# The last group of a two-layer kernel: a buffer for each unit, logits first, five pair jobs laid among the units

## The chip, the core and the metric

The kernel runs on one core of a Trainium2 chip. Its engines each work through their own queue of instructions in order and wait for one another on semaphores: TensorE (PE, matrix products into PSUM banks), VectorE (DVE), ScalarE (ACT), GpSimd (POOL, which also issues the indirect DMAs here) and SyncE (SP, which issues DMAs). The metric is the device time of one execution in microseconds (us).

## The reference

The input is 8 sequences of 256 tokens with 256 channels (2048 rows). Two layers follow, each `x + attention(xn) + experts(xn)` with `xn = layernorm(x)`.

- Layer 0: a scan with four decays behind one 256x256 product, and eight gated experts (`silu(gate) * up`, then `down`), all of them computed for every token and summed by router weights.
- Layer 1 attention: `r = sigmoid(x Wr)`, `k = x Wk`, `v = x Wv`; `state = cumsum(k v / scale) * scale`; `out = r * state` is normalised over a whole sequence (mean and variance of 256 tokens by 256 channels) and multiplied by `Wo`.
- Layer 1 experts: `logits = x gate_w`, the best two of eight experts per token, gates by a softmax of their two logits, and the sum of the two experts' 256x256 products with their biases.

All products are done in three passes of split operands (high and low parts), so each is three times as many matmuls as it looks.

## The kernel before

The rows go through in four groups of 512 (two sequences, four tiles of 128 rows). In each group PE computes layer 0 expert by expert; layer 1 of group g runs beside layer 0 of group g+1.

Layer 1's experts are computed sparsely for the first three groups: each token's normalised row is scattered by expert into a table in HBM (two copies of each token, for its two experts), and in the last group the table is read back in 31 pieces of 128 rows. Two pieces make a **unit** (16 units, the last has one piece). One unit goes through `unit_transpose(u)` on PE, `unit_high(u)` on ACT and `unit_low(u)` on DVE (the two parts of the transposed piece), `unit_product(u)` on PE (by the piece's own expert), `unit_out(u)` on ACT (PSUM to SBUF, into `made`), and `return_rows(u)` on POOL: two indirect DMAs that scatter the finished rows to their tokens' places in HBM (`returned`). `made` is a ring of eight buffers; `unit_out(u)` for u of 8 and more waits until the rows of unit u-8 are stored.

For the last group itself layer 1's experts are dense: 16 **pair jobs** (`expert_pair`, four pairs of experts by four tiles), each six matmuls of 512 columns on PE and two multiply-adds on DVE (`pair_add`). Six PSUM banks serve the jobs in turn.

Order of the last group's tail, from the end of layer 0 on:

- PE: units 4 to 8, the transposes of y; `project_rkv_half` (r, k, v of one sequence) with units 9 and 10 between the halves; the router's products (`logits`), unit 11, `router_end` (a transpose of the logits), units 12 to 15; then the 16 pair jobs with the products for the sequence moments (`moments`) after jobs 2 and 5 and the transposes of the gates after job 4; then `project_o`.
- DVE: the lower parts of the units with the two attention halves (start, scan, end) between them; then the gates (`gates_start`, `gates_end`, `spread_gates`), the 16 `pair_add`, with `moments_middle` after job 1 and `moments_end` after job 4; the result.
- ACT: the high parts and outputs of the units; `logits_out` after unit 9's output, `tanh_gap` (for the gates) after the last unit; then, when `moments_end` is done (`gain_ready`), `att_norm` and `att_high`, the gates' copy, and the DMAs that store the group's rows.
- POOL: `return_rows` of all units in order, a wait for all of them to be stored, three `join` DMAs that add the returned rows to the earlier groups' sums, `att_low(LAST)` (which waits for `att_high`), and six `add_fetched` (second copies of the rows). SP fetches the second copies, waits for each `add_fetched` and stores its rows.

PE waits that matter: `unit_product(u)` for `unit_lo` of u and for the output of unit u-2; `router_end` for ACT's copies; `project_o` for `att_low`, `gain_ready` and the gates' copy.

## Time and profile before

| | us |
|---|---|
| median of 3 runs (435.53 to 435.96) | 435.84 |
| span of the profiled execution, first to last instruction | 432.4 |
| median less span: what lies around it | 3.4 |
| PE busy | 418.7 (97%) |
| DVE busy | 345.3 (80%) |
| ACT busy | 183.5 (42%) |
| POOL busy | 171.1 (40%) |

The profile gives no own time of the profiled execution beyond its span. Engines overlap, so the busy times don't add up. A matmul's row shows when it starts and a modelled end; matmuls overlap by their pipeline, so what a group takes is read from start to start. The granted TensorE clock was full (1.000) over the whole span.

### The profile page before, as it was taken

Reading aid. Unit: us, or ns where it says so; the run is one execution under the profiler, and the core shown is the slowest. Engines: PE = TensorE matmul, PEld = TensorE weight load, DVE = VectorE, ACT = ScalarE, POOL = GpSimd, SP = SyncE. Lnnn points to the kernel's source line nnn. Section 1 sums busy time; section 2 is a strip of 40 time slices with the busy share of each in tenths; the row PEclk is TensorE's granted clock in tenths of the full one; section 3 lists DMA queues with packets and bytes.
Section 4 is the critical chain, followed back from the end, with each engine's and each line's share of the span. In section 5 each row is a group of like instructions: output and inputs, shape, how many; then the busy total and the mean of one; then the engine's idle time right before and its main releaser. Section 6 shows DMA issues by size and latency. Waiting matters only on the chain.

```text
span 432.4 us, 7453 instructions
## 1 busy us (share of the span) xinstructions
PE 418.7 (97%) x2488; PEld 364.5 (84%) x2488; DVE 345.3 (80%) x1087; ACT 183.5 (42%) x361; POOL 171.1 (40%) x200
## 2 busy tenths in 40 slices
PE   7999999999999999999999999999999999889797
PEld 5788888978898989878899988788899889878686
DVE  6799998898997678889967689899876757365795
ACT  4845554442363446432634253425252443324130
POOL 1556469631055103410347425101520255617465
PEclk9999999999999999999999999999999999999999
DMA  8992799920011210000111200000205645312297
GB/s 274 399 324 89 235 299 289 294 82 2 1 49 50 99 50 2 0 0 2 37 62 52 96 2 1 2 0 14 86 2 156 192 129 157 127 36 87 74 246 240
DMA packets 30373, 46.87 MB, mean 108 GB/s; under 512 B 2696, under 2 KB 24480, under 8 KB 29824
## 3 DMA queue, kind: packets, MB, share of 16 engines
q1 hardware_dynamic: 25984, 35.75, 26.7%
q0 software_dynamic: 3360, 9.85, 7.8%
q10 hardware_dynamic: 992, 0.81, 0.6%
q8 instruction: 20, 0.33, 0.3%
q14 instruction: 17, 0.14, 0.1%
HBM read 22.74 MB, written 23.65 MB: 107 GB/s over the span
## 4 chain that ended last, share of the span: by engine, by line
PE 82%; DVE 9%; issue 2%; another core or an unknown queue 2%; ACT 2%; DMA 1%; POOL 1%; SPq 0%; DVEq 0%; ACTq 0%; POOLq 0%
PE D L710 24%; PE G L710 21%; PE U L710 21%; PE M L710 9%; PE D L741 1%; DVE mid_lo L1372 1%; DMA gu_factors<-lora_gu 1%; DVE mid L1495 1%; DVE rows L1509 1%; PE M L858 1%; PE M L733 1%; DVE carry_gain L1733 1%; PE M L833 1%; POOL rows L572 1%
## 5 line engine op out<-in xcount | busy, mean ns | idle before, releaser
L710 PE MATMUL D<-w_hi,mid_hi 128*128 128x256 f32 x260 | 74.1, 285 | 0.2 <-DVE rows L1509 0.2
L710 PE MATMUL D<-w_hi,mid_lo 128*128 128x256 f32 x260 | 73.6, 283 | 0.0
L710 PE MATMUL D<-w_lo,mid_hi 128*128 128x256 f32 x260 | 73.5, 283 | 0.0
L1112 ACT ACTIVATE mid<-G 128x512 f32<-128x512 f32 x64 | 37.8, 594 | 72.5 <-PE G L710 41.3
L1495 DVE TENSOR_TENSOR mid<-mid,U 128x512 f32<-128x512 f32 x64 | 42.7, 683 | 22.3 <-ACT mid L1112 10.5
L553 POOL TENSOR_TENSOR w_lo<-w_raw,w_hi 128x512 fp32r<-128x512 f32 x35 | 50.4, 1469 | 22.8 <-ACT w_hi L1081 12.1
L1509 DVE SCALAR_TENSOR_TENSOR rows<-D,weight,rows 128x256 f32<-128x256 f32 x128 | 54.0, 476 | 6.8 <-PE D L710 4.5
L1081 ACT ACTIVATE mid_hi<-mid 128x512 fp32r<-128x512 f32 x64 | 39.8, 631 | 38.4 <-DVE mid L1495 36.7
L1372 DVE TENSOR_TENSOR mid_lo<-mid,mid_hi 128x512 fp32r<-128x512 f32 x64 | 48.8, 782 | 4.9 <-ACT mid_hi L1081 3.3
L710 PEld LDWEIGHTS D<-w_hi,mid_hi 128*128 128x128 f32 x260 | 49.8, 191 | 1.7 <-issue 0.9
L710 PE MATMUL G<-xT_hi,w_hi 128*128 128x512 f32 x126 | 50.4, 400 | 0.3 <-POOL w_lo L553 0.3
L710 PEld LDWEIGHTS D<-w_lo,mid_hi 128*128 128x128 f32 x260 | 49.8, 192 | 0.7
L710 PEld LDWEIGHTS D<-w_hi,mid_lo 128*128 128x128 f32 x260 | 49.8, 191 | 0.0
L710 PE MATMUL U<-xT_hi,w_hi 128*128 128x512 f32 x126 | 49.4, 392 | 0.1
L710 PE MATMUL G<-xT_lo,w_hi 128*128 128x512 f32 x126 | 49.3, 392 | 0.0
L710 PE MATMUL G<-xT_hi,w_lo 128*128 128x512 f32 x126 | 49.1, 390 | 0.0
L710 PE MATMUL U<-xT_hi,w_lo 128*128 128x512 f32 x126 | 49.1, 390 | 0.0
L710 PE MATMUL U<-xT_lo,w_hi 128*128 128x512 f32 x126 | 49.0, 389 | 0.0
L637 POOL DMA_INDIRECT sorted_rows<-weighted,slots x24 | 25.2, 1052 | 54.2 <-ACT weighted L1198 48.1
L594 POOL TENSOR_TENSOR scan_part<-scan_part,gamma 128x256 f32<-128x256 f32 x16 | 11.3, 740 | 59.6 <-ACT scan_part L1142 59.6
L710 PEld LDWEIGHTS U<-xT_hi,w_hi 128*128 128x128 f32 x126 | 23.7, 188 | 5.4 <-issue 0.5
L710 PEld LDWEIGHTS G<-xT_hi,w_lo 128*128 128x128 f32 x126 | 23.7, 188 | 5.2
(369 smaller groups left out, 955.8 us busy)
## 6 DMA issues: line engine op xcount, KB each, us to landing
sorted_rows<-weighted SPq DMA_DIRECT2D x8, 1542.0 KB, 18.0
stage<-sorted_rows SPq DMA_DIRECT2D x31, 128.5 KB, 2.1
w_raw<-weights SPq DMA_DIRECT2D x2, 1280.0 KB, 14.8
w_raw<-weights SPq DMA_DIRECT2D x2, 1024.0 KB, 23.1
rows<-x SPq DMA_DIRECT2D x7, 256.0 KB, 3.0
w_raw<-weights SPq DMA_DIRECT2D x2, 768.0 KB, 9.1
part<-rows SPq DMA_DIRECT2D x12, 128.0 KB, 2.1
sums_gate<-part SPq DMA_DIRECT2D x3, 512.0 KB, 6.8
```

The costliest lines, as they stand in the source:

```text
L553: nc.gpsimd.tensor_tensor(flat, w_raw[:, n, :], w_hi[:, n, :, :].rearrange("p k d -> p (k d)").bitcast(F32), ALU.subtract).then_inc(pool_l ...
L572: ins = nc.gpsimd.tensor_tensor(rows[0][:, t, :], rows[0][:, t, :], beta[:, :], ALU.add)
L594: nc.gpsimd.tensor_tensor(scan_part[:, t, :], scan_part[:, t, :], gamma[:, :], ALU.mult)\
L637: nc.gpsimd.indirect_dma_start(sorted_rows[:, :], bass.IndirectOffsetOnAxis(slots[:, q, j:j + 1], 0), weighted[j][:, t, :], None).then_inc ...
L710: ins = nc.tensor.matmul(out_ap, a, b, start=(first and n == 0), stop=(last and n == 3 * len(pairs) - 1))
L733: ins = nc.tensor.transpose(MT[k][:, t * P:(t + 1) * P], ln[:, t, k * P:(k + 1) * P], ident[:, :])
L741: ins = nc.tensor.matmul(bank[0:2 * E, :], routers[:, layer, k, :, :].rearrange("p a e -> p (a e)"), part[:, k, :], start=n == 0, stop=n = ...
L1081: return nc.scalar.activation(o, i, ACT.Copy)
L1112: nc.scalar.activation(mid[:, c, :], GU[2 * c][:, :], ACT.Silu).then_inc(silu_ready, 1)
L1372: return v.tensor_tensor(o, i, hi.bitcast(F32), ALU.subtract)
L1495: v.tensor_tensor(mid[:, c, :], mid[:, c, :], GU[2 * c + 1][:, :], ALU.mult)\
L1509: ins = v.scalar_tensor_tensor(rows[g % 2][:, t, :], DN[t // 2][:, (t % 2) * D:(t % 2 + 1) * D], weight0[:, t, ORDER[e]:ORDER[e] + 1], row ...
```

## The change

- `made` gets 16 buffers instead of a ring of 8, one for each unit, in places of weights that are spent by then; the waits of `unit_out` for the ring go, and `made_stored` becomes one semaphore that is waited for at the end.
- The router's products come before `project_rkv_half(g, 0)`, `router_end` between its k and v, into the bank M0 instead of U0; PE waits for `logit1_read` before `unit_transpose(10)`. ACT copies the logits right after unit 8's output, and `tanh_gap` follows `tanh_r_half(g, 0)`, ahead of unit 9's high part. DVE does `gates_start` ahead of `unit_low(9)` and `gates_end` between the starts of the two attention halves.
- Pair jobs 0 to 3 are laid ahead of units 12 to 15, job 4 ahead of the last unit's product. DVE adds jobs 0, 1 and 2 between units 12 and 15. The scans and ends of the attention halves come later in DVE's order, among units 10 to 14.
- Jobs use four banks instead of six: job j waits for the add of job j-4 (before: of j-6).
- In the jobs that are left, `moments(g, 0)`, `transpose_gates` and `moments(g, 1)` come after jobs 6, 7 and 9 (before: 2, 4 and 5), `moments_middle` and `moments_end` on DVE after the adds of jobs 5 and 8 (before: 1 and 4).

Its core:

```diff
-                for n in ("down4", "down5", "gate6", "up6", "down6", "gate7", "up7", "down7")]
+                for n in ("down4", "down5", "gate6", "up6", "down6", "gate7", "up7", "down7",
+                          "mix", "gate0", "up0", "down0", "gate1", "up1", "down1")]
+        made.append(over("made_low_mix", w_lo_at, "mix", D, 2)[:, :].rearrange("p (i d) -> p i d", i=2))
...
             def project_rkv_half(g, h):
                 for name, bank in (("r", GU[2 * h]), ("k", GU[2 * h + 1]), ("v", DN[h])):
+                    if name == "v" and h == 0:
+                        router_end(M0, 1, g)
...
             def expert_pair(g, job):
-                bank = (GU + MT)[job % 6]
+                bank = GU[job % 4]
-                elif job > 5:
-                    pe.wait_ge(y_added, job - 5)
+                else:
+                    pe.wait_ge(y_added, job - 3)
...
                     pe.wait_ge(yT_lo_ready, at(g, KC, KC))
+                    logits(g)
                     project_rkv_half(g, 0)
                     unit_transpose(9)
                     project_rkv_half(g, 1)
+                    pe.wait_ge(logit1_read, at(g, 1, 1))
                     unit_transpose(10)
                     unit_product(9, owners)
-                    pe.wait_ge(k_used, at(g, KC, 1))
-                    logits(g)
                     unit(11, owners)
-                    router_end(U0, 1, g)
                     for u in range(12, UNITS):
+                        expert_pair(g, u - 12)
                         unit(u, owners)
+                    expert_pair(g, 4)
                     unit_product(UNITS - 1, owners)
-                    for job in range(JOBS):
+                    for job in range(5, JOBS):
                         expert_pair(g, job)
-                        if job == 2:
+                        if job == 6:
                             pe.wait_ge(unit_evicted, UNITS)
                             moments(g, 0)
-                        if job == 4:
+                        if job == 7:
                             transpose_gates(g)
-                        if job == 5:
+                        if job == 9:
                             moments(g, 1)
...
             def unit_out(u):
                 act.wait_ge(unit_ps, u + 1)
-                if u >= RINGS:
-                    act.wait_ge(made_stored[u % RINGS], stored_by(u, u % RINGS))
...
                     unit_out(8)
+                    logits_out(g, 1)
                     tanh_r_half(g, 0)
+                    tanh_gap(g)
                     unit_high(9)
...
                     y_low(g)
+                    gates_start(g)
+                    unit_low(9)
                     attention_half_start(g, 0)
-                    attention_half_scan(g, 0)
-                    unit_low(9)
-                    attention_half_end(g, 0)
+                    gates_end(g)
                     attention_half_start(g, 1)
                     unit_low(10)
+                    attention_half_scan(g, 0)
                     unit_low(11)
+                    attention_half_end(g, 0)
+                    unit_low(12)
                     attention_half_scan(g, 1)
-                    unit_low(12)
+                    pair_add(g, 0)
+                    unit_low(13)
                     attention_half_end(g, 1)
-                    for u in range(13, UNITS):
-                        unit_low(u)
+                    pair_add(g, 1)
+                    unit_low(14)
                     moments_start(g)
-                    gates_start(g)
-                    gates_end(g)
+                    pair_add(g, 2)
+                    unit_low(15)
                     spread_gates(g)
-                    for job in range(JOBS):
+                    for job in range(3, JOBS):
                         pair_add(g, job)
-                        if job == 1:
+                        if job == 5:
                             moments_middle(g)
-                        if job == 4:
+                        if job == 8:
                             moments_end(g)
```

## Rows read from the trace of the kernel before

**Rows 1.** The page's first line.

```profile
span 432.4 us, 7453 instructions
```

**Rows 2.** Busy time in one window: stretch, length, then PE, PEld, DVE, ACT, POOL.

```profile
374.44:426.29 51.85, 46.66 (x287) 40.47 (x286) 33.17 (x105) 14.29 (x29) 29.30 (x29) 1.00 0.44 127
```

**Rows 3.** Timeline of PE: start, us, instruction, idle time before it.

```profile
402.73 0.38 PE L710 MATMUL D<-w_hi 128*128 x1 [2.64 <-ACT made_up L1081]
```

**Rows 4.** Timelines of PE, ACT and DVE, 375 to 383.

```profile
375.76 0.28 PE L710 MATMUL G<-yT_hi,w_lo 128*128 128x256 f32 x1
...
377.20 0.28 PE L710 MATMUL U<-yT_hi,w_lo 128*128 128x256 f32 x1
...
380.12 0.60 ACT L1186 ACTIVATE r_half<-G 128x512 f32<-128x512 f32 x1 [2.98 <-PE D L710]
...
382.33 0.69 DVE L1518 TENSOR_TENSOR ln<-U,carry_gain 128x512 f32<-128x512 f32 x1 [8.76 <-remote]
```

**Rows 5.** Timeline of POOL, 370 to 390.

```profile
370.87 0.97 POOL L646 DMA_INDIRECT returned<-made_gate,w_raw  x1 [2.16 <-ACT made_gate L1081]
...
379.79 0.97 POOL L646 DMA_INDIRECT returned<-made_down,w_raw  x1 [0.30 <-issue]
389.35 0.97 POOL L646 DMA_INDIRECT returned<-made_down,w_raw  x1 [8.59 <-ACT made_down L1081]
```

**Rows 6.** Timelines of ACT and PE: the logits' copies and transpose.

```profile
388.93 1.10 ACT L1081 ACTIVATE weighted<-U 16x128 f32<-16x128 f32 x4 [0.33 <-PE U L741]
...
391.10 0.27 PE L747 MATMUL U<-ident,weighted 128*128 128x128 f32 x1
```

**Rows 7.** Timeline of DVE: a unit's low part, and the gates.

```profile
390.69 0.69 DVE L1372 TENSOR_TENSOR w_lo<-M,w_hi 128x512 fp32r<-128x512 f32 x1 [1.14 <-ACT w_hi L1081]
...
402.88 0.22 DVE L1566 COPY den_e<-U 128x64 f32<-128x64 f32 x1
...
405.62 0.17 DVE L1577 TENSOR_SCALAR top_w<-th 128x4 f32<-128x4 f32 x1 [0.27 <-ACT th L1190]
...
406.80 0.38 DVE L1642 MEMSET gates_row<- 128x384 f32 x1
```

**Rows 8.** Line 1081 on ACT, 380 to 404: ns min/median/max of a unit's high part.

```profile
L1081 ACT ACTIVATE w_hi<-M x7: 378/599/605, 382.5 to 401.7; 128x512 fp32r<-128x512 f32 x6, 128x256 fp32r<-128x256 f32 x1
```

**Rows 9.** Timeline of PE: two transposes of units, first pair job, `project_o`.

```profile
391.21 0.60 PE L858 MATMUL M<-ident,stage 128*128 128x128 f32 x4
...
393.07 0.60 PE L858 MATMUL M<-ident,stage 128*128 128x128 f32 x4
...
403.54 0.40 PE L710 MATMUL G<-w_hi,yT_hi 128*128 128x512 f32 x1
...
426.29 0.28 PE L941 MATMUL D<-bias_w,gatesT 96*128 96x256 f32 x1
```

**Rows 10.** Timeline of DVE: first and last of `moments_end`, one `pair_add`.

```profile
412.92 0.15 DVE L1346 TENSOR_SCALAR newton<-D 128x2 f32<-128x2 f32 x1
...
415.08 0.16 DVE L1699 TENSOR_TENSOR shift_g<-small_in,shift_g 128x4 f32<-128x4 f32 x1
...
416.07 0.99 DVE L1708 SCALAR_TENSOR_TENSOR rows<-G,small_in,rows 128x256 f32<-128x256 f32 x2
```

**Rows 11.** Timelines of POOL, SP and ACT from 410 on.

```profile
410.79 2.77 POOL L651 DMA_DIRECT2D sums_gate<-returned  x3 [2.10 <-DMA returned<-made_down,w_raw]
417.12 1.29 POOL L606 TENSOR_TENSOR mid_lo<-ln,mid_hi 128x512 fp32r<-128x512 f32 x1 [3.56 <-ACT mid_hi L1081]
...
420.02 7.54 POOL L658 TENSOR_TENSOR sums_gate<-sums_gate,fetched 128x512 f32<-128x512 f32 x6
...
421.34 6.58 SPq L522 DMA_DIRECT2D out<-sums_gate  x6
...
427.98 2.65 ACTq L1320 DMA_DIRECT2D out<-rows  x4
```

**Rows 12.** Line 522 (SP's stores): from issue to landing.

```profile
DMA to landing us min/median/max: 2.0/2.7/4.2
```

More of the change, by code:

```diff
@@ L35 @@
 STAGES = 8
-RINGS = 8
 WIDE_UNITS = range(4, 9)
@@ L189, in build @@
         made = [over(f"made_{n}", w_hi_at, n, D, 2)[:, :].rearrange("p (i d) -> p i d", i=2)
-                for n in ("down4", "down5", "gate6", "up6", "down6", "gate7", "up7", "down7")]
+                for n in ("down4", "down5", "gate6", "up6", "down6", "gate7", "up7", "down7",
+                          "mix", "gate0", "up0", "down0", "gate1", "up1", "down1")]
+        made.append(over("made_low_mix", w_lo_at, "mix", D, 2)[:, :].rearrange("p (i d) -> p i d", i=2))
+        assert len(made) == UNITS
         sums_of = [over(f"sums_{n}", w_lo_at, n, D, TILES)[:, :].rearrange("p (t d) -> p t d", t=TILES)
@@ L354, in build @@
         unit_evicted = sem("unit_evicted")
-        made_stored = [sem(f"made_stored{n}") for n in range(RINGS)]
+        made_stored = sem("made_stored")
         joined = [sem(f"joined{g}") for g in range(LAST)]
@@ L416, in logit1_bank @@
         def logit1_bank(g):
-            return D1 if g < LAST else U0
+            return D1 if g < LAST else M0
         def unit_loads(u):
             return 16 * sum(len(UNIT_TILES[n]) for n in range(u % STAGES, u + 1, STAGES))
-        def stored_by(end, ring):
-            return 16 * sum(len(UNIT_TILES[u]) for u in range(ring, end, RINGS))
         def side_by_side(rows_in, first):
@@ L514, in _ @@
                 load_unit(u)
-            for n in range(RINGS):
-                sp.wait_ge(made_stored[n], stored_by(UNITS, n))
+            sp.wait_ge(made_stored, 16 * PIECES)
             for g in range(LAST):
@@ L646, in return_rows @@
                     nc.gpsimd.indirect_dma_start(returned[:, :], bass.IndirectOffsetOnAxis(to_row[:, n:n + 1], 0),
-                                                 made[u % RINGS][:, i, :], None).then_inc(made_stored[u % RINGS], 16)
+                                                 made[u][:, i, :], None).then_inc(made_stored, 16)
             def join(g):
@@ L685, in _ @@
                 return_rows(u)
-            for n in range(RINGS):
-                pool.wait_ge(made_stored[n], stored_by(UNITS, n))
+            pool.wait_ge(made_stored, 16 * PIECES)
             for g in range(LAST):
@@ L899, in expert_pair @@
                     need(f"expert{2 * pair + 1}")
-                bank = (GU + MT)[job % 6]
-                if job == 1:
-                    pe.wait_ge(logit1_read, at(g, 1, 1))
+                bank = GU[job % 4]
                 if job < 4:
                     pe.wait_ge(k_used if job % 2 else r_ready, at(g, KC, c + 1))
-                elif job > 5:
-                    pe.wait_ge(y_added, job - 5)
+                else:
+                    pe.wait_ge(y_added, job - 3)
                 cols = slice(t * P, (t + 1) * P)
@@ L938, in project_o @@
                     o = proj_at(g, t)
-                    if g == LAST and t >= 2:
-                        pe.wait_ge(y_added, JOBS - 7 + t)
                     nc.tensor.matmul(o, gatesT[:, cols], bias_w[:, :], start=True, stop=False)
@@ L1227, in unit_out @@
                 act.wait_ge(unit_ps, u + 1)
-                if u >= RINGS:
-                    act.wait_ge(made_stored[u % RINGS], stored_by(u, u % RINGS))
                 n = len(UNIT_TILES[u])
-                copy(made[u % RINGS][:, 0:n, :], unit_banks(u)[1][:, 0:n * D].rearrange("p (i d) -> p i d", i=n))\
+                copy(made[u][:, 0:n, :], unit_banks(u)[1][:, 0:n * D].rearrange("p (i d) -> p i d", i=n))\
                     .then_inc(unit_evicted, 1)
@@ L1306, in group @@
                     unit_out(9)
-                    logits_out(g, 1)
                     unit(11)
@@ L1312, in group @@
                     unit_out(UNITS - 1)
-                    tanh_gap(g)
                     for c in range(KC):
@@ L1707, in pair_add @@
                         back(ins)
-                    ins = v.scalar_tensor_tensor(rows[g % 2][:, t, :], (GU + MT)[job % 6][:, i * D:(i + 1) * D],
+                    ins = v.scalar_tensor_tensor(rows[g % 2][:, t, :], GU[job % 4][:, i * D:(i + 1) * D],
                                                  gates[:, t, 2 * pair + i:2 * pair + i + 1], rows[g % 2][:, t, :],
@@ L1881, in group @@
                     y_low(g)
+                    gates_start(g)
+                    unit_low(9)
                     attention_half_start(g, 0)
-                    attention_half_scan(g, 0)
-                    unit_low(9)
-                    attention_half_end(g, 0)
+                    gates_end(g)
                     attention_half_start(g, 1)
                     unit_low(10)
+                    attention_half_scan(g, 0)
                     unit_low(11)
+                    attention_half_end(g, 0)
+                    unit_low(12)
                     attention_half_scan(g, 1)
-                    unit_low(12)
+                    pair_add(g, 0)
+                    unit_low(13)
                     attention_half_end(g, 1)
-                    for u in range(13, UNITS):
-                        unit_low(u)
+                    pair_add(g, 1)
+                    unit_low(14)
                     moments_start(g)
-                    gates_start(g)
-                    gates_end(g)
+                    pair_add(g, 2)
+                    unit_low(15)
                     spread_gates(g)
-                    for job in range(JOBS):
+                    for job in range(3, JOBS):
                         pair_add(g, job)
-                        if job == 1:
+                        if job == 5:
                             moments_middle(g)
-                        if job == 4:
+                        if job == 8:
                             moments_end(g)
```

## The prediction

> **What bounds the kernel now.** I read the page first, then the windows, the timelines of the five queues over the last 60 us, and the chain of waits. The page's span is 432.4 us [rows 1]; 435.84 less that leaves 3.4 us around it, which I add at the end. Everything the diff touches lies behind the product of unit 8, that is after 374.44. From there to `project_o` at 426.29 PE is busy 46.66 of 51.85 us [rows 2], at full granted clock, so at least 5.2 us are idle. A stream of dense matmuls can't be shortened; only this idle time can be won. Its largest piece is 2.64 us in front of the last unit's product [rows 3].
>
> Next I look at what those waits wait for. ACT's tanh of r starts at 380.12, though r's last matmul started at 375.76, and DVE's first k product starts at 382.33, though k's last matmul started at 377.20 [rows 4]: PE's work was over, and the others heard of it 4 to 5 us late. In that stretch POOL issues indirect DMAs back to back, from 370.87 to 379.79 (eight, 1.27 apart, 0.97 us each), and at 382.3, some 2.5 us after the last issue, everything starts at once; POOL's next issue is at 389.35 [rows 5]. I read it so: during a long run of indirect DMAs PE's signals are held back, let through singly, and all released when the run has landed.
>
> *The Trainium skill, "Perfetto Trace Analysis", section "Per-instruction lifecycle: what the profiler-reported window actually captures", says that a matmul's end is estimated and the signal's way is not in the profile. So the late hearing could also be late work. The trace leans against late work: r and k were heard 2.2 us apart (380.12, 382.33) where the work is 1.44, though that alone doesn't settle it [rows 4]. If it was late work, logits that stand first are heard first, and the sum is that of the first rival below.*
>
> **The change part by part.**
>
> *Own buffers.* The ring's waits are removed. No idle time of ACT in this stretch is ended by a store, and the late outputs wait for PE. I take nothing; bounds: 0 to 0.3 us gained (a few extra waits in ACT's queue), nothing lost.
>
> *Logits first.* The work on PE, ACT and DVE is the same; its place is new. The pending signals at 376 are now the logits, then r, then k. POOL's issues up to 379.79 belong to units 5 to 8 and don't move, so I put the logits into r's place: heard at 380.1. ACT copies 1.1 us [rows 6], to 381.2. `router_end` is a new wait in PE's queue with v, unit 9's transpose and the whole second half behind it: PE has done r and k by about 378.2 (0.9 us of logits, two groups of 1.44) and stands 3 us. The transpose (0.27) ends at 381.6 and is heard when the run has landed, at 382.5. Bounds: heard at 378.5 (nothing held back) or 382.5.
>
> *Gates ahead of the units on DVE and ACT.* From the first gates instruction to the one after ACT's tanh are 2.74 us (402.88 to 405.62), `gates_end` takes 1.2 (to 406.80), a unit's low part 0.69 [rows 7], a high part 0.6 on ACT [rows 8]. `tanh_gap` stands in ACT's queue ahead of unit 9's high part, so unit 9 waits for the gates. The chain on DVE from 382.5: gates and tanh 2.75; high and low of unit 9, 1.3; k and v products of half 0, two of 0.69 with their gaps, 1.5; `gates_end` 1.2; half 1, 1.45; low of unit 10, 0.7: 391.4. PE, from 382.3 with v (1.44, the step between r's and k's last matmuls) and r, k, v of half 1, two transposes and one transpose with product (1.86), comes there at about 390.6, so product 10 starts at 391.4, bound by DVE. This is the price of the new order: 8.9 us of DVE and ACT in front of product 10.
>
> *Pair jobs among the units.* Transpose and product of a unit are 1.86 us (391.21 to 393.07), the sixteen jobs with all between them 22.75 (403.54 to 426.29), so a job is 1.36 [rows 9]. A unit now comes every 3.2 us. That covers a unit's way through ACT and DVE (0.6 + 0.7 and the queue, 2 to 2.5 with one add before it), which 1.86 didn't, and it is over POOL's 2.55 per unit, so POOL's runs break off and the late holding back that cost 2.64 us goes. From product 10: 1.5 + 4 x 1.86 + 0.8 (last product, 402.73 to 403.54) + 22.75 = 32.5. `project_o` starts at 391.4 + 32.5 = 423.9, against 426.29: 2.4 us of idle time won.
>
> *Four banks instead of six.* From job 4 on, job j needs the add of job j-4, which lies 4 x 1.36 = 5.4 us back. An add takes 0.9 (two halves, 0.99 with overlap), the longest thing between two adds, `moments_end`, 2.3 us (412.92 to 415.24) [rows 10]. Both fit; nothing taken, at most 0.5 lost if DVE arrives behind.
>
> *Moments later.* `gain_ready` (end of `moments_end`) was at 415.24, 11.0 us ahead of `project_o`. Now the second moments product follows job 9: six jobs, 8.2 us, ahead of `project_o`, less 0.1, and `moments_end` 2.3 us behind it: 5.8 us ahead, at 418.1. `project_o` is still covered: `att_low` ends 4.8 us after `gain_ready`. What is late next is on POOL. Its queue holds two `att_low` and, behind them, six additions of the fetched rows: they began at 417.12 and 420.02 and took 7.54, and SP's last store was issued at 427.6 [rows 11]. A store lands after 2.0 to 2.7 us [rows 12], ACT's last issue at 430.3 was 2.1 from the end; I take 2.4. So POOL's tail ran from `gain_ready` 415.24 to 430.0, 14.75 us, and 2.4 us were left under 432.4. With the gain at 418.1 it ends at 432.85. The joins wait for the last unit's rows: before, from its product's end at 403.54 to the first join at 410.79 were 7.25 us, with several returns queued on POOL; now that product ends at 391.4 + 1.5 + 4 x 1.86 + 5 x 1.36 + 0.8 = 408.0 with one return to issue. At 7.25 again the first join would move 4.4 us to 415.2 and the additions, if they were then held by its landing, to 424.4, 1.5 later than `att_low` lets them; with one return instead of several I take 3.5 to 4, and no hold.
>
> **The sum.** PE's own tail is 432.4 - 426.29 = 6.1 us behind the start of `project_o`: 430.0. POOL's tail ends at 432.85 and is the later. Span 432.85, plus 3.4: **436.3 us**. PE wins 2.4 us and POOL's stores take all of it: the relative place of `gain_ready` moved by 5.2 us.
>
> **Rivals.**
>
> *Logits come through early.* If nothing is held back ahead of them, r and k end at 378.2, the gates start at 378.5 and product 10 at 387.4; `project_o` 4.0 us sooner, at 419.9, POOL's tail at 428.9, time 432.3: faster. For it: the logits are ready at 375.4, 0.6 us before r's signal was, and earlier in POOL's run. Against: r's, ready at 376, came only at 380.1 [rows 4].
>
> *Signals are held back among the units again.* One mechanism: returns of units 9 and 10 reach POOL 2.8 us apart, later ones 3.2; it issues 2.55 per unit. From the point where a run gets to four or more issues without a break, the signal of a transpose comes 2 us or more late, and the 3.2 us no longer cover the unit's way. Price: 2.0 to 2.6, what it cost in [rows 3]: `project_o` at 426.2, POOL's tail 435.1, time 438.5: slower. For it: it happened before with the same POOL rate. Against: the margin of 0.65 us per unit.
>
> *POOL's tail isn't what ends.* Then PE's is: 430.0 + 3.4 = 433.4, faster. It would need additions that don't stand behind `att_low` in POOL's queue; they do, so I give it 0.03.
>
> **How the numbers follow.** Forecast 0.48, its own range 435.4 to 437.2 (a store's landing by 0.4, the chain in front of product 10 by 0.5 either way); early logits 0.24; held back again 0.22; POOL not last 0.03; anything else 0.03, half to each side. I count under 0.2% (0.87 us) as no change, about what a measurement here can tell. Of the forecast 0.32 lies within that of 435.84, 0.15 above, 0.01 below. Faster 0.01 + 0.24 + 0.03 + 0.01 = 0.29; same 0.32; slower 0.15 + 0.22 + 0.02 = 0.39. Range 432.4 to 438.5.
>
> **What would show it.** In the changed kernel: the logits' copies on ACT near 380 (right) or near 377 (first rival); `gates_start` near 382.5; product 10 right behind unit 10's low part, near 391.4; no PE wait over 1 us from there on (a wait of 2 us among units 12 to 15 is the second rival); `project_o` at 423.9; the last `moments_end` instruction 5.8 us ahead of it; POOL's six additions beginning right behind `att_low`, after 422; and SP's last store issued after ACT's, where before it was the other way round. If SP's stores are done before ACT's, the sum is wrong in its last step; if `project_o` starts before 421 or after 425.5, in its first.

## The result, and the profile after

The changed kernel takes 437.75 us (median of 20 runs, 436.93 to 438.86) where the kernel before, run beside it, takes 436.41: ratio 1.0035, 95% interval 1.0024 to 1.0045. It is slower by 1.5 us (the ratio; the medians differ by 1.3). The kernel before varies more than most variants below (the medians of its five sessions run from 434.30 to 436.41, and in one of them its five longest executions, 437.20 to 437.84, have a mean granted clock of 0.992), so ratios of different sessions agree only to some tenths of a per cent. The profiled execution's span went from 432.4 to 435.3, further than the times: every timed execution takes 1.7 to 1.8 us more than its span (437.00 and 435.3 for the profiled one of the changed kernel), so the profiled one of the kernel before took, by estimate, 434.1, less than any of the 20 beside the changed kernel (lowest 434.86). (At the head of the tail, 370 us, this trace runs 0.35 later than that of before; times below are as the traces have them.)

The page's first line, and PE's busy time from unit 8's product to `project_o` (columns: stretch, length, PE busy, granted clock, DMA share, GB/s):

```profile
span 435.3 us, 7440 instructions
```

```profile
374.95:423.30 48.35, 45.85 (x286) 1.00 0.30 93
```

PE stands idle 2.5 us where it stood 5.2 [rows 2], and starts `project_o` at 423.30 where it was 426.29 [rows 9]. So PE won 3.0 us and the kernel lost 1.5. Timelines (start, us, instruction, idle time before it and what ended it) of PE, DVE and ACT, which answer to [rows 4, 6, 7, 10, 11]:

```profile
379.57 0.33 PE L744 MATMUL M<-ident,weighted 128*128 128x128 f32 x1 [0.81 <-ACT weighted L1077]
...
390.91 0.38 PE L707 MATMUL D<-w_hi 128*128 x1 [0.52 <-DVE w_lo L1366]
...
423.30 0.28 PE L936 MATMUL D<-bias_w,gatesT 96*128 96x256 f32 x1
```

```profile
382.89 0.23 DVE L1560 COPY den_e<-M 128x64 f32<-128x64 f32 x1 [8.96 <-remote]
...
417.37 0.16 DVE L1693 TENSOR_TENSOR shift_g<-small_in,shift_g 128x4 f32<-128x4 f32 x1
...
426.86 0.42 DVE L1715 TENSOR_TENSOR rows<-rows,M 128x256 f32<-128x256 f32 x1 [0.42 <-PE M L707]
```

```profile
378.42 1.10 ACT L1077 ACTIVATE weighted<-M 16x128 f32<-16x128 f32 x4 [0.84 <-remote]
...
425.00 2.66 ACTq L1314 DMA_DIRECT2D out<-rows  x4
```

The logits are copied at 378.42, `router_end`'s transpose runs at 379.57 and is heard at 382.89; product 10 starts at 390.91; the last result is added at 426.86. The rest of the loss is on POOL (timeline, answering to [rows 5, 11]):

```profile
371.23 0.97 POOL L644 DMA_INDIRECT returned<-made_gate,w_raw  x1 [2.26 <-ACT made_gate L1077]
...
380.13 0.97 POOL L644 DMA_INDIRECT returned<-made_mix,w_raw  x1 [0.30 <-issue]
...
406.93 0.97 POOL L644 DMA_INDIRECT returned<-made_up,w_raw  x1 [0.30 <-issue]
410.16 0.97 POOL L644 DMA_INDIRECT returned<-made_down,w_raw  x1 [2.26 <-issue]
411.43 0.97 POOL L644 DMA_INDIRECT returned<-made_down,w_raw  x1 [0.30 <-issue]
412.71 0.99 POOL L644 DMA_INDIRECT returned<-made_low_mix,w_raw  x1 [0.30 <-issue]
415.44 2.77 POOL L649 DMA_DIRECT2D sums_gate<-returned  x3 [1.74 <-DMA returned<-made_low_mix,w_raw]
...
421.06 1.29 POOL L604 TENSOR_TENSOR mid_lo<-ln,mid_hi 128x512 fp32r<-128x512 f32 x1 [0.36 <-ACT mid_hi L1077]
424.67 7.58 POOL L656 TENSOR_TENSOR sums_gate<-sums_gate,fetched 128x512 f32<-128x512 f32 x6 [2.32 <-DMA sums_gate<-returned]
```

Three things are to be seen. The six additions no longer begin behind `att_low` (which ends at 422.35) but wait 2.32 us for the landing of the first join. That join is issued at 415.44, 4.65 us later than before. And in front of unit 14's first return (410.16) POOL stands 2.26 us, though ACT had finished that unit's rows at 406.05; the profile calls it "issue", which means that it knows no reason. What follows on the DMA engines (windows: stretch, length, granted clock, DMA share, GB/s):

```profile
426.00:428.00 2.00, 1.00 1.08 213
428.00:430.00 2.00, 0.92 1.00 288
430.00:432.00 2.00, 0.50 1.06 394
432.00:434.00 2.00, 0.50 1.06 409
```

The DMA engines are full to the end: first with the joins, at some 210 GB/s, and from about 429 with the rows that they held up, at some 400. Before, they had room at 426 to 432 (shares of 0.72, 0.75 and 0.39 in these windows), and a store of SP landed in 2.7 us; here its median is 4.2.

### The profile page after: what moved, and what is told of

Read it like the earlier page. It is cut to its first block, busy times and chain, and to the rows that moved or that the text cites. A ratio compares the mean times of both kernels' runs of the same rounds, so it can differ in the third digit from the quotient of the medians.

```text
span 435.3 us, 7440 instructions
## 1 busy us (share of the span) xinstructions
PE 418.9 (96%) x2488; PEld 364.5 (84%) x2488; DVE 345.7 (79%) x1087; ACT 183.6 (42%) x361; POOL 170.7 (39%) x200
## 4 chain that ended last, share of the span: by engine, by line
PE 78%; DVE 11%; issue 3%; POOL 2%; another core or an unknown queue 2%; ACT 2%; DMA 1%; POOLq 0%; DVEq 0%; ACTq 0%
PE D L707 23%; PE G L707 21%; PE U L707 20%; PE M L707 7%; PE D L738 1%; DVE mid_lo L1366 1%; DVE mid L1489 1%; DVE rows L1503 1%; POOL sums_gate L656 1%; DVE carry_gain L1727 1%; PE M L857 1%; DMA rows<-x 1%; PE M L832 1%; DVE gamma L1729 1%
## 5 line engine op out<-in xcount | busy, mean ns | idle before, releaser
L1366 DVE TENSOR_TENSOR mid_lo<-mid,mid_hi 128x512 fp32r<-128x512 f32 x64 | 49.7, 797 | 4.8 <-ACT mid_hi L1077 3.3
## 6 DMA issues: line engine op xcount, KB each, us to landing
sorted_rows<-weighted SPq DMA_DIRECT2D x8, 1542.0 KB, 20.1
```

The costliest lines, as they stand in the source:

```text
L1366: return v.tensor_tensor(o, i, hi.bitcast(F32), ALU.subtract)
```

## The experiments

Each variant was timed in five rounds (without returns 5 to 8: three) against the kernel before on the same chip, so ratios are what can be compared. "Head" is the start of the first return behind 370 us, ahead of nearly all that the edits touch. "First join" and "additions" and "last result" are starts in the profiled execution; "stand" is POOL's idle time ahead of unit 14's first return (0.30 is the usual step).

| kernel | ratio, 95% interval | head | stand | first join | additions | last result | span |
|---|---|---|---|---|---|---|---|
| before | 1 | 370.87 | 0.30 | 410.79 | 420.02 | 429.85 | 432.4 |
| changed | 1.0035 (1.0024 to 1.0045) | 371.23 | 2.26 | 415.44 | 424.67 | 426.86 | 435.3 |
| without returns 5 to 8 | 0.9935 (0.9914 to 0.9955) | - | 0.30 | 410.45 | 419.65 | 423.91 | 430.2 |
| two additions on DVE | 1.0020 (1.0009 to 1.0030) | 371.10 | 2.97 | 414.23 | 423.53 | 426.63 | 434.1 |
| moments earlier | 1.0026 (1.0017 to 1.0035) | 370.93 | 2.94 | 413.96 | 423.10 | 426.42 | 433.7 |
| jobs behind the units | 1.0012 (1.0003 to 1.0021) | 370.74 | 2.26 | 413.05 | 422.09 | 429.95 | 433.1 |
| code moved by six | 1.0009 (0.9995 to 1.0024) | 371.12 | 2.96 | 414.23 | 423.44 | 426.64 | 434.0 |
| fetches spaced out | 1.0054 (1.0034 to 1.0075) | 371.46 | 2.96 | 414.63 | 423.05 | 427.04 | 436.8 |
| before + own buffers | 1.0014 (0.9995 to 1.0033) | 371.29 | 3.28 | 414.61 | 423.87 | 429.62 | 434.5 |
| changed, 8 semaphores | 0.9992 (0.9978 to 1.0007) | 371.98 | 0.30 | 414.66 | 423.92 | 427.65 | 434.5 |
| two jobs, 8 semaphores | 0.9989 (0.9974 to 1.0004) | 371.49 | 0.30 | 412.51 | 421.72 | 430.38 | 433.0 |
| jobs behind, 8 sem. | 1.0010 (0.9997 to 1.0023) | 371.37 | 0.30 | 413.04 | 422.25 | 432.15 | 434.7 |
| two jobs, moments later | 0.9980 (0.9962 to 0.9998) | 371.48 | 0.30 | 413.28 | 422.49 | 430.53 | 433.4 |
| before + own buffers, 8 sem. | 0.9989 (0.9972 to 1.0005) | 371.38 | 0.30 | 411.56 | 421.14 | 430.62 | 433.2 |

Starts of two rows are best compared less their heads. Even then some of the difference is no effect of an edit. Up to the rows of unit 14 the changed kernel and four others (two additions on DVE, moments earlier, fetches spaced out, and, but for six memsets long before, code moved by six) run the same work, yet ACT's outputs of units 13 and 14 start differently. Timelines of ACT, in the changed kernel and with the code moved by six:

```profile
404.30 0.60 ACT L1077 ACTIVATE made_up<-D 128x512 f32<-128x512 f32 x1 [2.72 <-remote]
...
405.45 0.60 ACT L1077 ACTIVATE made_down<-D 128x512 f32<-128x512 f32 x1 [0.28 <-PE D L707]
```

```profile
402.40 0.60 ACT L1079 ACTIVATE made_up<-D 128x512 f32<-128x512 f32 x1 [1.01 <-PE D L709]
...
406.83 0.60 ACT L1079 ACTIVATE made_down<-D 128x512 f32<-128x512 f32 x1 [1.14 <-remote]
```

Unit 13's output comes 33.1 us behind the head in the changed kernel (and with its 8 semaphores) and 31.2 to 31.4 in the four, where unit 14's comes late instead. The first join is issued 44.2 us behind the head in the changed kernel and 43.0 to 43.2 in the four. There is one trace of each, so how often it goes which way isn't known.

### What ends the kernel: `gain_ready`, the additions, or the joins?

**Moments earlier.** The changed kernel with this:

```diff
-                        if job == 6:   # moments(g, 0)
+                        if job == 5:
-                        if job == 7:   # transpose_gates
-                        if job == 9:   # moments(g, 1)
+                        if job == 6:
+                        if job == 7:
```

(and on DVE `moments_middle` after the add of job 4, `moments_end` after that of job 6).

> The changed kernel with the moments and gates earlier: first moments product behind job 5 instead of 6, the transposes of the gates behind 6 instead of 7, the second product behind 7 instead of 9, so that gain_ready comes near 414.8 instead of 417.5. Theory (the additions wait for the landing of the first join, whatever att_low does): the additions begin near 424.7 as before, time 437.7, ratio to before 1.003. Rival (the step of the prediction: gain_ready sets POOL's tail): the additions begin near 422.0 and the time falls by 2.7, to 435.0, ratio 0.997.

Timelines of DVE and POOL:

```profile
414.21 0.16 DVE L1693 TENSOR_TENSOR shift_g<-small_in,shift_g 128x4 f32<-128x4 f32 x1
```

```profile
413.96 2.78 POOL L649 DMA_DIRECT2D sums_gate<-returned  x3 [1.75 <-DMA returned<-made_low_mix,w_raw]
416.26 3.06 POOL L604 TENSOR_TENSOR mid_lo<-ln,mid_hi 128x512 fp32r<-128x512 f32 x2
423.10 7.44 POOL L656 TENSOR_TENSOR sums_gate<-sums_gate,fetched 128x512 f32<-128x512 f32 x6 [3.78 <-DMA sums_gate<-returned]
```

`gain_ready` comes 3.2 us sooner, and POOL spends it waiting: 3.78 us for the join, 9.14 after its issue (9.23 in the changed kernel). The additions came at 423.10, between the two expectations, because the join was issued 1.5 us sooner than in the changed kernel, which the edit doesn't explain (head and unit 13's output do, as said above); behind the join they began as late as there. The ratio's interval overlaps that of the changed kernel. So `gain_ready` sets nothing here.

**Two additions on DVE.**

```diff
-            for n in range(2 * LAST):
+            for n in range(2 * LAST - 2):
                 add_fetched(n)
...
                     result(g)
+                    dve.wait_ge(joined[LAST - 1], 16)
+                    dve.wait_ge(fetched_rows[LAST - 1], 16)
+                    # two v.tensor_tensor adds of the last group, counted on summed_late for SP
```

> The changed kernel with the last two of the six additions on DVE behind the result, instead of POOL. Theory (the joins' landing and POOL's six additions behind it end the kernel): POOL's four from 424.7 to 429.7, DVE's two from the third join's landing near 429.1 to 430.5, SP's last store issued near 430.6 instead of 432.3: span 433.6, time 436.0, ratio to before 0.999. Rival (PE's tail and ACT's stores end it, or the stores land late for want of bandwidth): no change, 435.3 and 1.003.

DVE's timeline, and windows of the DMA engines:

```profile
428.41 1.29 DVE L1908 TENSOR_TENSOR sums_gate<-sums_gate,fetched 128x512 f32<-128x512 f32 x2 [1.36 <-DMA sums_gate<-returned]
```

```profile
428.00:430.00 2.00, 1.00 1.06 393
430.00:432.00 2.00, 0.60 1.07 405
```

The last of SP's stores was issued by 430.1, near where it was expected, and only 0.15% was won of the expected 0.45%, with intervals that overlap: the rival held. From the first join to the end of the span the two kernels take the same, 19.87 and 19.86 us. From the third join's landing on the DMA engines move 393 to 405 GB/s at full share, and the output has to go through them. What ends the changed kernel is the joins and then the bytes behind them. The table shows it without any more model: from first join to end of span are 19.7 to 20.1 us in eight kernels (the changed one and the three rows below it, jobs behind, code moved, before + own buffers, changed with 8 semaphores). Where PE comes later than that, its last result counts, 2.5 to 2.9 us ahead of the end (before, and the last four rows; two jobs with the moments later fits both, 20.1 and 2.9). The run with spaced fetches fits neither.

**Fetches spaced out.**

```diff
             for g in range(LAST):
+                if g:
+                    sp.wait_ge(joined[g - 1], 16)
                 sp.dma_start(fetched[g], ...)
```

> The changed kernel with SP's second and third fetch each waiting for the join of the group before. Theory (the first join lands late because the three fetches, 1.5 MB, go ahead of it over the same DMA engines): the first join lands about 2 us earlier, the additions begin near 422.5 instead of 424.67, SP's last store is issued near 430.5 instead of 432.3: time 436, ratio to before 0.999. Rival (the join's own way sets its landing, 4.4 us from its issue to its first data): additions at 424.7, and the later fetches then cost: time 437.7 or more, ratio 1.003 or more.

```profile
423.05 2.54 POOL L658 TENSOR_TENSOR sums_gate<-sums_gate,fetched 128x512 f32<-128x512 f32 x2 [0.47 <-DMA sums_gate<-returned]
429.42 4.92 POOL L658 TENSOR_TENSOR sums_gate<-sums_gate,fetched 128x512 f32<-128x512 f32 x4 [3.82 <-DMA fetched<-returned]
```

POOL's timeline: the first join landed 8.4 us behind its issue instead of 9.2, so the second and third fetch ahead of it cost it 0.8 and not 2 (the first still went ahead); the additions of the second group then waited 3.8 us for their fetch. It is the slowest of all.

### Where POOL's stand comes from

**Code moved by six.** Six one-word memsets ahead of the first return in POOL's queue:

```diff
+            for i in range(6):
+                nc.gpsimd.memset(stats0[0:1, 0, i:i + 1], 0.0)
             for u in range(UNITS):
                 return_rows(u)
```

> The changed kernel with six one-word memsets ahead of the first return in POOL's queue, run long before while POOL waits: they do nothing but move the returns six instructions further on in POOL's code. In all four kernels with the new code POOL stands 2.3 to 3 us at the same instruction, in front of unit 14's first return, though its wait for ACT had been passed. Theory (the stand hangs on the place in the code): it moves to an earlier unit, POOL catches up, the first join is issued some 2 us earlier than 415.4 and the additions begin near 422.6: time 435.8, 0.5% less than the changed kernel, ratio to before 0.999. Rival (it hangs on what POOL's DMAs or the other engines do there): still in front of unit 14's return, time and ratio as the changed kernel, 1.003.

```profile
405.02 0.96 POOL L644 DMA_INDIRECT returned<-made_up,w_raw  x1 [0.30 <-issue]
408.95 0.97 POOL L644 DMA_INDIRECT returned<-made_down,w_raw  x1 [2.96 <-issue]
```

The stand (POOL's timeline) is in front of the same return, unit 14's first. Six instructions don't move it; this theory fell. Nor does a fetch of instructions go with it: the instruction queues moved a piece at 406.5 to 407.0 and one at 410.5 to 411.0 in the changed kernel, and at 407.0 to 407.5 and 411.0 to 411.5 in the one with eight semaphores below, which has a head 0.75 later and no stand. The ratio of 1.0009 has too wide an interval to say more.

Not all of the stand is without a reason, though. Here unit 14's rows were ready only at 407.43 (ACT's row above), and the return was issued 1.52 us later. Where POOL plainly waits for ACT it issues 0.75 behind the output's end (404.90 to 405.65 for unit 13 in the changed kernel). So 0.8 of the 2.96 are unexplained, and as much in the three other kernels with a stand of 2.94 to 2.97. In the changed kernel, with the jobs behind and in before + own buffers the rows were ready (406.05, 403.72, 403.39) well ahead of POOL's next step (408.20, 405.83, 405.28), and 1.96, 1.96 and 2.98 are unexplained.

**Before + own buffers.** The diff's parts on `made` and `made_stored`, the one semaphore with them, in the kernel before, and nothing else.

> The kernel before with the buffers of their own for the units and the one semaphore of the returns, nothing else of the change. Theory (the prediction's step: the ring's waits cost nothing): time as before, ratio 1.000. Rival (the shorter code of POOL's returns is what brings POOL's stand in front of unit 14's return): unit 14's first return 2 us or more behind the one before it, the first join 2 us later than 410.8, the additions held by its landing to 420 or 421: ratio 1.000 to 1.003.

```profile
404.01 0.97 POOL L644 DMA_INDIRECT returned<-made_up,w_raw  x1 [0.30 <-issue]
408.27 0.97 POOL L644 DMA_INDIRECT returned<-made_down,w_raw  x1 [3.28 <-issue]
...
414.61 2.78 POOL L649 DMA_DIRECT2D sums_gate<-returned  x3 [2.81 <-DMA returned<-made_low_mix,w_raw]
...
423.87 7.50 POOL L656 TENSOR_TENSOR sums_gate<-sums_gate,fetched 128x512 f32<-128x512 f32 x6 [3.91 <-DMA sums_gate<-returned]
```

POOL's timeline: this part alone brings the stand, and puts the first join off to 414.61 and the additions to 423.87, with the old order of the work. Of the 3.8 us that the join is later, the kernel before had some 1.8 to spare (410.79 + 19.8 = 430.6 against 432.4); its profiled span is 2.1 longer, but its timed ratio, 1.0014, can't be told from 1.

**Changed kernel with eight semaphores.**

```diff
-        made_stored = sem("made_stored")
+        made_stored = [sem(f"made_stored{n}") for n in range(8)]
...
-  made[u][:, i, :], None).then_inc(made_stored, 16)
+  made[u][:, i, :], None).then_inc(made_stored[u % 8], 16)
```

(and SP and POOL wait for all eight at the end).

> The changed kernel with eight semaphores for the returns, unit u on semaphore u % 8, as the kernel before has them, in place of the one; the buffers stay one for each unit. In all seven kernels with one semaphore and 31 returns POOL stood 2 to 3 us in front of the 29th return; the kernel before, with eight, did not, nor did the one with 23 returns on one. Theory (that stand comes with the 29th return counted on one semaphore): unit 14's first return follows at once, the first join is issued about 2 us earlier than in the changed kernel (near 413.4 on its clock) and the additions begin near 422.4, where att_low ends: time 2 us below the changed kernel, ratio to before 0.999. Rival (the buffers or the order of the work bring it): the stand is there as before, ratio 1.003.

```profile
407.76 0.97 POOL L645 DMA_INDIRECT returned<-made_up,w_raw  x1 [0.30 <-issue]
409.03 0.97 POOL L645 DMA_INDIRECT returned<-made_down,w_raw  x1 [0.30 <-issue]
...
414.66 2.78 POOL L650 DMA_DIRECT2D sums_gate<-returned  x3 [2.10 <-DMA returned<-made_low_mix,w_raw]
...
423.92 7.49 POOL L657 TENSOR_TENSOR sums_gate<-sums_gate,fetched 128x512 f32<-128x512 f32 x6 [0.76 <-DMA sums_gate<-returned]
```

POOL's timeline: the stand is gone, the additions wait 0.76 for the join instead of 2.32, and the ratio falls from 1.0035 to 0.9992, by 0.43% or 1.9 us; the intervals don't meet. The join came at 414.66 and not near 413.4, because this run's head is 0.75 later; from the head on it is 1.5 us earlier than in the changed kernel, which was held at unit 13 in the same way. With eight semaphores nothing is left of the slowdown that the interval (0.9978 to 1.0007) can tell. The two other pairs of the table that differ by the semaphores alone show the stand come and go, but no time that can be told apart: before + own buffers 1.0014 and 0.9989, jobs behind 1.0012 and 1.0010. So the one semaphore costs 1.9 us by the ratios and 1.5 by the traces in this kernel, where the joins end it.

**Before + own buffers with eight semaphores.** The same edit on the kernel before with own buffers.

> The kernel before with a buffer of its own for each unit and its eight semaphores kept (the ring's waits gone, nothing else). Theory (the buffers cost and win nothing, the one semaphore brought POOL's stand): no stand in front of unit 14's return, the first join near 410.8, the additions behind att_low near 420: ratio 1.000 within 0.1%. Rival (the buffers bring the stand, or ACT and POOL running further ahead hold PE's signals back longer): the stand of 2 to 3 us is there, or PE waits over 3 us among the last units: ratio 1.002 or more.

No stand (unit 14's first return at 405.93, after the usual 0.30), the first join at 411.56; PE's wait in front of the last product is 2.68, as in [rows 3]; ratio 0.9989 with 1 inside the interval. No worth of the buffers themselves can be told from nothing.

### Are PE's signals held back, or is PE late?

**Without returns 5 to 8.**

```diff
             for u in range(UNITS):
-                return_rows(u)
+                if u not in range(5, 9):
+                    return_rows(u)
```

(with the counts of `made_stored` to match, and a fill of `returned` from x in group 1).

> The changed kernel without the returns (POOL's indirect DMAs) of units 5 to 8; their rows in DRAM are filled from x some 200 us earlier, so those rows of the output are not the reference's. Theory (PE's signals are held back while a run of indirect DMAs is on its way): ACT copies the logits near 376.0 instead of 378.42, DVE starts the gates near 379.0 instead of 382.89, product 10 starts near 387.1 instead of 390.91, and all behind it moves with it by 3.5 to 4: span near 431.5, time near 434. Rival (the signals are late because PE's work is late): gates at 382.9, product 10 at 390.9, span 435.3 as before.

Timelines of ACT, DVE and POOL:

```profile
375.59 1.11 ACT L1086 ACTIVATE weighted<-M 16x128 f32<-16x128 f32 x4 [0.33 <-PE M L747]
```

```profile
378.58 0.23 DVE L1569 COPY den_e<-M 128x64 f32<-128x64 f32 x1 [4.98 <-PE M L753]
```

```profile
410.45 2.78 POOL L655 DMA_DIRECT2D sums_gate<-returned  x3 [1.74 <-DMA returned<-made_low_mix,w_raw]
```

With these returns left out the logits are copied 2.8 us sooner (375.59 against 378.42) and the gates start 4.3 us sooner, and the last result comes 3.0 us sooner (the 1.0% in the ratio holds the absent stand too). PE's work was done in time and its signals were held back while the returns ran. *The Trainium skill, "Perfetto Trace Analysis", section "Per-instruction lifecycle: what the profiler-reported window actually captures", says that a matmul's end is estimated and that its signal's way is not in the profile. Here the estimate held: the copy follows the logits' modelled end, 375.56, by 0.03 us when no return is on its way.*

### What the order of the jobs is worth

**Jobs behind the units.**

```diff
                     for u in range(12, UNITS):
-                        expert_pair(g, u - 12)
                         unit(u, owners)
-                    expert_pair(g, 4)
                     unit_product(UNITS - 1, owners)
-                    for job in range(5, JOBS):
+                    for job in range(JOBS):
```

(moments, gates and DVE's adds as in the kernel before; logits first as in the changed one).

> The changed kernel with all sixteen pair jobs behind the last unit's product, and the moments and gates among them where the kernel before has them; the logits and gates stay first. Theory (laying jobs among the units wins PE the wait in front of the last product and pays for it by a later last return): the wait of 2 to 2.6 us in front of the last product is back, project_o starts near 426, the first join is issued near 410.5 instead of 415.4, the additions begin right behind att_low near 420; PE's tail ends: span near 432.5, time 436.0, ratio 0.999. Rival (the logits and gates in front are what costs): 437.7 or more, ratio 1.003 or more. Second rival (no signal is held back any more): project_o near 423.5, time near 433.5.

PE's and POOL's timelines:

```profile
397.94 0.38 PE L707 MATMUL D<-w_hi 128*128 x1 [0.87 <-DVE w_lo L1364]
...
401.39 0.38 PE L707 MATMUL D<-w_hi 128*128 x1 [1.54 <-DVE w_lo L1364]
```

```profile
407.79 0.96 POOL L644 DMA_INDIRECT returned<-made_down,w_raw  x1 [2.26 <-issue]
...
413.05 2.77 POOL L649 DMA_DIRECT2D sums_gate<-returned  x3 [1.73 <-DMA returned<-made_low_mix,w_raw]
```

PE's waits came back as expected (2.4 us, `project_o` at 426.39); the join did not come at 410.5, because POOL's stand is here too. **The same with eight semaphores** was to show PE's tail alone (eight semaphores differ from the run before in nothing else):

> The kernel with all sixteen jobs behind the last unit's product, logits first, now with the eight semaphores. Theory (without POOL's stand nothing of the joins is late and PE's 2.4 us of waits end the kernel): the first join 2 us earlier than there (411.0 against 413.05), the additions begin behind att_low near 420, PE's tail ends, project_o near 426: span near 432.3, ratio 0.999. Rival (the joins' landing is what ends it in any order): additions held again, ratio as there, 1.001 or more.

It did not go as expected: without the stand the first join still came at 413.04, PE waited longer among the last units, 1.72 and 2.02 us in front of the last two products, and PE's last result, at 432.15, ended the kernel. Less the heads the join came 0.6 us sooner than with one semaphore, and `project_o` (428.59) 1.6 later. POOL's returns ran closer together there, which would hold PE's signals longer; that this is the cause wasn't tried.

**Two jobs ahead of the last product**, eight semaphores (the edit is against the kernel before this one, with all jobs behind):

```diff
                     for u in range(12, UNITS):
+                        if u > 13:
+                            expert_pair(g, u - 14)
                         unit(u, owners)
                     unit_product(UNITS - 1, owners)
-                    for job in range(JOBS):
+                    for job in range(2, JOBS):
```

> The same eight semaphores, and only two of the sixteen pair jobs ahead of the last unit's product, each laid where PE waited in the kernel with all jobs behind (job 0 ahead of unit 14, job 1 ahead of unit 15); moments and gates where the kernel before has them, logits first. Theory (two jobs fill PE's waits and the last return is not put off): the last product ends near 404, the first join is issued near 411, the additions begin near 420 behind att_low, project_o starts near 423.7: both tails end near 430.3, ratio to before 0.995. Rival (POOL still stands, or signals are held among the units so that PE waits elsewhere): span 432.5 or more, ratio 1.000 or more.

```profile
407.96 0.38 PE L918 MATMUL D<-mv_g,bias_raw 128*128 128x2 f32 x2 [1.45 <-issue]
```

PE's timeline: its waits among the units shrank to 0.5, but ACT's output of the last unit came late (407.53, after 2.31 idle) and the moments, which wait for it, stood 1.45 us. Neither the join (412.51, not 411) nor PE (last result at 430.38) came as early as expected; ratio 0.9989.

**Two jobs, moments later:** `moments(g, 0)`, the gates and `moments(g, 1)` behind jobs 4, 5 and 6, DVE's parts behind the adds of jobs 3 and 5.

> The kernel with eight semaphores and two jobs ahead of the last product, with the first moments product behind job 4 instead of 2, the gates behind 5 and the second product behind 6. There PE waited 1.45 us in front of the moments for the last unit's eviction, heard late. Theory: that wait goes, PE's last results come 1.4 us earlier, gain_ready is earlier than there or the same, the additions begin as there at the first join's landing (near 421.7): both tails end near 431.7, ratio to before 0.996. Rival (the additions and their stores are what ends it): span 433.0, ratio 0.999 as there.

The wait in front of the moments is gone and PE's last result is no earlier (430.53): smaller waits stand in other places. At 0.9980 (0.9962 to 0.9998) it is the only kernel with all its work that the interval puts ahead of the one before, by 0.9 us. That the order of the work wins this is not shown: the three executions of the kernel before on that chip with a mean granted clock of 0.999 or more took 434.50, 434.95 and 435.27, and this one's eleven at 1.000 took 434.71 to 435.57.

## Why the prediction was right and wrong

- **The forecast and what came.** Forecast was 436.3, 0.1% above before; 0.35% came, inside the range of 432.4 to 438.5 and, as 437.4 on the same base of 435.84, just outside the forecast's own 435.4 to 437.2. The picture, PE wins and POOL's tail takes it back, was right, but what made POOL's tail late was another thing, so that the sign came out is in part luck. The step that failed is in the paragraph on the moments: "with one return instead of several I take 3.5 to 4, and no hold".
- **The joins.** From the last product's modelled end to the first join were 7.93 us (407.51 to 415.44), not 3.5 to 4. The bound named there came true almost to the number: join at 415.2 and additions at 424.4 were the far end; 415.44 and 424.67 were measured. Between ends far apart it chose the wrong one, against the row that it had (7.25), because it counted one return in POOL's queue where three were left (two of unit 14) and knew nothing of the stand. The 7.93 are 0.69 to POOL's next step, 1.96 by which the stand is longer than a step, 2.55 for two more steps, and 2.73 from the last return to the join. The prediction's second rival had a share in this, on POOL and not on PE: unit 13's output was held to 404.30, which cost PE nothing but put off POOL's returns; in the four kernels without that hold the join was issued 1.0 to 1.2 us sooner.
- **Own buffers, "I take nothing".** True of the buffers as far as can be told (0.9989, 1 inside), false of the line that came with them: one semaphore for all returns costs 1.5 to 1.9 us here. The paragraph didn't look at it. Without it the changed kernel is at 0.9992, which is no change, as forecast, though by another way than the sum's.
- **`gain_ready` sets POOL's tail.** It came where it was put (417.5 against 418.1) and decided nothing, as the run with earlier moments shows. Before, the additions did begin right behind `att_low` [rows 11], but there the first join's landing (410.79 + 9.2 = 420.0) came at the same time: the row fitted both, and the prediction took one.
- **Landing.** A store was taken at 2.4 us. With the DMA engines full behind the late joins its median was 4.2, and the last one, issued at 432.3, took 3.0. That is 0.6 of the 0.9 us between the bound's end (434.4) and the 435.3; 0.3 are the additions' later start. [rows 12] had a longest of 4.2, which the prediction left out.
- **The 3.4 us around the span.** They hold 1.7 us that lie around every execution and 1.7 by which the profiled execution of the kernel before was faster than the median. Forecast and base both have them, so the forecast difference of 0.45 us isn't touched.
- **Logits heard at 380.1.** They came at 378.42, and `router_end` stood 0.81 us and not 3, but the gates won nothing by it: `router_end`'s own signal was held to the end of the run, and the gates started at 382.89 (forecast 382.5), product 10 at 390.91 (391.4), `project_o` at 423.30 (423.9). The run without returns shows what the first rival would have been worth, 4.1 us at product 10 (386.79) and 3.0 at `project_o` (420.35), and that its condition was not met.
- **Held back among the units.** It happened once more (ACT's output of unit 13 started at 404.30 after 2.72 idle) and the jobs covered it, as forecast: no wait of PE over 0.6 behind product 10. On POOL it was not without cost, as said of the joins. PE's own tail would have ended at about 429.4 (last result 426.86 plus 2.55, as before); 430.0 was forecast.

## What to carry to other kernels

When a stage's end depends on a transfer, follow the last byte: here the end was the first join plus 19.8 us wherever PE was early, and filling the matrix engine's idle time in front of the last product put that byte off. Where a row of before fits two causes at once (additions behind `att_low`, and the landing at the same moment), price the one that the change moves most. Treat a change of semaphores as a change of its own, and run it alone. Before some tenths of a per cent are put to an edit, see how far kernels differ that do the same work up to there.

## What was not expected of the hardware

- POOL stood 2.26 to 3.28 us in front of the 29th of 31 returns counted on one semaphore, in all seven kernels that had this; less the usual step and the wait for ACT's rows, 2.0 to 3.0 us in three of them and 0.8 in four. With eight semaphores (six kernels, before among them) it stepped on after 0.30, and so it did in front of the same unit with 23 returns on one, where there is no 29th. Moving the code by six instructions didn't move it. Why the 29th return stands is not shown; only that it goes with the one semaphore.
- While POOL issues indirect DMAs back to back PE's signals are held, and in the changed kernel the last of them came at 382.9, 2.8 us behind the last issue (380.13); with the run left out the same signal came 0.04 us behind the modelled end (378.54 to 378.58). Whether it is the issuing or the data on their way that holds them, no run here tells apart.
- The first join, an accumulating DMA of 512 KB, landed 9.0 to 9.3 us after its issue in every kernel in which the additions waited for it, but for the one with spaced fetches (8.4); so two of the three fetches, 1 MB, account for some 0.8 us of it. What it takes with no fetch ahead of it, no run here shows.
